# Two LSTMs, a gated scan and a sampled mask in a row: the second LSTM's products repacked to 64 columns, x added through an identity, and a first stage without GpSimd's subtraction

**Profile.** How to read it: one execution, slowest core, us unless ns; L and a number is a source line. 1 busy time by engine, 2 the same in 40 slices (tenths; PEclk the granted TensorE clock), 3 DMA queues, 4 the chain that set the end, 5 groups by cost and what they waited for, 6 DMA issues and landing times. The chain is left out here.

```text
span 7628.8 us, 410562 instructions
## 1 busy us (share of the span) xinstructions
PE 5466.4 (72%) x171584; PEld 4389.8 (58%) x171584; DVE 5606.0 (73%) x36100; ACT 2248.6 (29%) x12975; POOL 789.1 (10%) x2128
## 2 busy tenths in 40 slices
PE   1588888888888888888805667677666777666776
PEld 1466666666666666666604555555555555555555
DVE  7777777777777777777797767667776667777666
ACT  4422222222222222222243222222222222222222
POOL 5100000000000000000001000000000000000000
PEclk5899999999999999999958999999999999999999
DMA  2011111111111111111120000000000000000001
GB/s 89 21 33 34 34 34 33 34 34 30 34 34 34 34 33 34 34 30 34 54 104 2 0 0 0 0 0 0 0 0 0 0 0 0 0 0 0 0 0 44
DMA packets 263705, 167.33 MB, mean 22 GB/s; under 512 B 14192, under 2 KB 252912, under 8 KB 262640
## 3 DMA queue, kind: packets, MB, share of 16 engines
q1 hardware_dynamic: 263664, 166.82, 7.1%
HBM read 44.60 MB, written 24.64 MB: 9 GB/s over the span
## 5 line engine op out<-in xcount | busy, mean ns | idle before, releaser
L464 PE MATMUL q_PA<-scratch,q_H 128*8 128x256 f16 (+1 forms) x32768 | 1258.4, 274 | 1061.4 <-DVE q_H L727 1061.4
L464 PE MATMUL p_PA<-scratch,p_H 128*8 128x256 f16 (+1 forms) x32768 | 1258.2, 274 | 644.8 <-DVE p_H L727 642.0
L464 PEld LDWEIGHTS q_PA<-scratch,q_H 128*8 128x8 f16 (+1 forms) x32768 | 648.1, 90 | 1489.6 <-DVE q_H L727 1349.3
L464 PE MATMUL q_PB<-scratch,q_H 128*8 128x256 f16 (+1 forms) x32768 | 1249.8, 273 | 0.0
L464 PE MATMUL p_PB<-scratch,p_H 128*8 128x256 f16 (+1 forms) x32768 | 1249.8, 273 | 0.0
L464 PEld LDWEIGHTS p_PA<-scratch,p_H 128*8 128x8 f16 (+1 forms) x32768 | 647.8, 90 | 1028.0 <-DVE p_H L727 885.1
L701 DVE STREAM_TRANSPOSE q_GT<-q_PA 128x192 f32<-128x192 f32 (+1 forms) x2048 | 526.4, 295 | 744.8 <-PE q_PA L464 744.8
L701 DVE STREAM_TRANSPOSE p_GT<-p_PA 128x192 f32<-128x192 f32 (+1 forms) x2048 | 517.9, 291 | 494.8 <-PE p_PA L464 494.8
L464 PEld LDWEIGHTS p_PB<-scratch,p_H 128*8 128x8 f16 (+1 forms) x32768 | 835.1, 92 | 59.3
L464 PEld LDWEIGHTS q_PB<-scratch,q_H 128*8 128x8 f16 (+1 forms) x32768 | 834.8, 92 | 59.6
L593 ACT ACTIVATE q_GBA<-q_PREA 128x24 f32<-128x24 f32 x1024 | 194.8, 190 | 1885.4 <-DVE q_PREA L706 1885.4
(11 more groups left out here) (243 smaller groups left out, 9364.3 us busy)
## 6 DMA issues: line engine op xcount, KB each, us to landing
xb<-scratch SPq DMA_DIRECT2D x372, 256.0 KB, 2.9
kept<-p_NORM SPq DMA_DIRECT2D x124, 128.0 KB, 1.9
scratch<-in_x_dram SPq DMA_DIRECT2D x8, 1024.0 KB, 5.6
out_dram<-xa SPq DMA_DIRECT2D x16, 512.0 KB, 5.9
scratch<-kept SPq DMA_DIRECT2D x4, 1984.0 KB, 7.8
xb<-kept SPq DMA_DIRECT2D x3, 1984.0 KB, 21.5
xb<-in_L_cond_Wx_dram SPq DMA_DIRECT2D x8, 384.0 KB, 7.0
xb<-in_L_cond_Wh_dram SPq DMA_DIRECT2D x8, 384.0 KB, 7.0
```

The source lines that it names most:

```text
L464: last = nc.tensor.matmul(half.banks[buf][Q * j:Q * j + rows, 0:GA * Q], H[:, u, k, 0:rows], w16[:, part, k, j, half_cols(half)], start=False,
```

**Starting point.**

- Time, median of 3: 7631.63 us (7630.5 to 7633.14)
- Profiled execution, its own time: 7630.57 us
- Its span in the trace: 7628.8 us, granted clock 0.97
- PE / PEld busy: 5466.4 / 4389.8 us (72% / 58%), 171584 instructions each
- DVE busy: 5606.0 us (73%), 36100 instructions
- ACT / POOL busy: 2248.6 / 789.1 us (29% / 10%)

**Reference program.**

```python
def _L0(x, rv):                                   # one mask for each sequence and feature
    ax = jnp.abs(x)
    pi = jnp.exp(2.0 * ax / jnp.sum(ax, axis=1, keepdims=True))
    cum = jnp.cumsum(pi / jnp.sum(pi, axis=1, keepdims=True), axis=1) + 0.001
    chosen = jnp.sum(cum <= rv[:, None, :], axis=1, keepdims=True)
    return x * (ax >= jnp.take_along_axis(ax, chosen, axis=1))

def _lstm(x, h0, Wx, Wh, b):                      # L1 and L3
    xW = jnp.einsum('ntd,dg->ntg', x, Wx) + b
    def step(carry, xw_t):
        h, c = carry
        a = xw_t + h @ Wh
        i, f, o = (sigmoid(a[:, n * 512:(n + 1) * 512]) for n in range(3))
        c = f * c + i * jnp.tanh(a[:, 1536:])
        h = o * jnp.tanh(c)
        return (h, c), h
    ...

x = x + _L0(x, cond)
x = x + _lstm(x, cond, L1_Wx, L1_Wh, L1_b)
x = x + _L2(x, cond, ...)                         # gates by einsum, then a normalised scan over the tokens
x = x + _lstm(x, cond, L3_Wx, L3_Wh, L3_b)
```

**Change tried.** In the second LSTM a PSUM bank holds one step. The 32 rows of a strip are 4 gates x 2 parts x 4 batch entries. The product of one gate takes a stationary window of 32 columns that is zero except for the 8 of that gate, and 64 columns of weights; all four gates add up in the same 64 columns. A half has 32 such sets (4 chunks of h x 4 gates x 2 weight parts), each on four strips, where it had 8 sets of 256 columns; the transposes read 64 columns for each half. x @ Wx + b is worked in tiles of 128 gate units x 128 columns (32 steps x 4 entries), half a tile a step, kept in a ring as units x tokens, copied by ScalarE into a padded 32-column operand two steps ahead, and added into the bank with 16 f32 products against columns of the identity. Sixteen tiles for the first steps are made before step 0. TensorE's loop body is two steps (eight before), that of VectorE and ScalarE 64 steps. In the first stage the flags are counted by an accumulating compare, and the token whose place equals the count is picked by a second one on VectorE; GpSimd keeps the last multiply only, and the compare of the running sum is put ahead of the reciprocal in VectorE's order.

```diff
...
-            for i in range(2, n_tiles + 3):
-                if i - 2 < n_tiles:
-                    n = i - 2
-                    pool.wait_ge(s["le"], n + 1)
-                    if n >= 2:
-                        pool.wait_ge(s["gat"], n - 1)
-                    nc.gpsimd.tensor_tensor(dd[n % 2], mk[:, n % 2, 0:T], mk[:, n % 2, 1:T + 1], ALU.subtract).then_inc(s["hot"], 1)
-                if i >= 3:
-                    n = i - 3
-                    pool.wait_ge(s["msk"], n + 1)
-                    nc.gpsimd.tensor_tensor(xt(n), xt(n), gm[:, n % 2, :], ALU.mult).then_inc(s["upd"], 1)
...
+            ones = m.one[:].broadcast_to([P, T + 1])
+            nc.vector.tensor_tensor_scan(places[:], ones, ones, -1.0, ALU.mult, ALU.add).then_inc(s["zs"], 1)
+            dve.wait_ge(s["zs"], 6)
...
-                if n >= 2:
-                    dve.wait_ge(s["hot"], n - 1)
-
-                nc.vector.tensor_scalar(mk[:, n % 2, 1:T + 1], pi[n % 2], 0.001, m.cond[:, c, b:b + 1], ALU.add, ALU.is_le).then_inc(s["le"], 1)
+                rv = m.cond[:, c, b:b + 1].broadcast_to([P, T])
+                nc.vector.scalar_tensor_tensor(pi[n % 2], pi[n % 2], 0.001, rv, ALU.add, ALU.is_le, accum_out=col(5, n)).then_inc(s["cnt"], 1)
 
             def mask(n):
-                dve.wait_ge(s["hot"], n + 1)
-                nc.vector.tensor_tensor_reduce(out=dd[n % 2], in0=dd[n % 2], in1=ax[n % 4], scale=1.0, scalar=0.0, op0=ALU.mult,
-                                               op1=ALU.add, accum_out=col(5, n)).then_inc(s["gat"], 1)
+                dve.wait_ge(s["cnt"], n + 1)
+                nc.vector.scalar_tensor_tensor(picked, places[:], col(5, n), ax[n % 4], ALU.is_equal, ALU.mult,
+                                               accum_out=col(6, n)).then_inc(s["gat"], 1)
                 dve.wait_ge(s["gat"], n + 1)
-
-                nc.vector.scalar_tensor_tensor(col(6, n), mk[:, n % 2, T:T + 1], BIG, col(5, n), ALU.mult, ALU.add).then_inc(s["gate2"], 1)
-                dve.wait_ge(s["gate2"], n + 1)
                 if n >= 2:
                     dve.wait_ge(s["upd"], n - 1)
-                nc.vector.tensor_scalar(gm[:, n % 2, :], ax[n % 4], col(6, n), 1.0, ALU.is_ge, ALU.add).then_inc(s["msk"], 1)
+                nc.vector.tensor_scalar(gm[:, n % 2, :], ax[n % 4][:, 0:T], col(6, n), 1.0, ALU.is_ge, ALU.add).then_inc(s["msk"], 1)
...
+def lstm_packed(nc, m, tag, x_all, weights, wh, b, wh_there):
...
+        xh = lambda which: XH[:, which * XH_STEP:(which + 1) * XH_STEP].rearrange("p (s k n) -> p s k n", s=2, k=NC)
+        slot_of = lambda t: (t + 2 * Q - AHEAD_T) % (2 * Q)
+        window = lambda a, k, g: a[:, k, 3 * 2 * B - 2 * B * g:3 * 2 * B - 2 * B * g + Q]
...
+            def h_sets(half):
+                return [(half, k, g, part) for k in range(NC) for g in range(4) for part in range(2)]
+
+            def h_product(half, k, g, part):
+                for j in range(NJ):
+                    at = (half.at + g * NF) * Q
+                    last = nc.tensor.matmul(half.bank[Q * j:Q * (j + 1), 0:NF * Q], window(H, k, g), w16[:, part, k, j, at:at + NF * Q],
+                                            start=False, stop=(k == NC - 1 and g == 3 and part == 1), skip_group_check=True)
+                return last
+
+            def inject(half, slot, first_of_bank=True):
+                for n, c in enumerate(half.ks):
+                    for j in range(NJ):
+                        last = nc.tensor.matmul(half.bank[Q * j:Q * (j + 1), n * Q:(n + 1) * Q], XS[:, slot, c, :],
+                                                m.ident[:, Q * j:Q * (j + 1)], start=(n == 0 and first_of_bank), stop=False, skip_group_check=True)
+                return last
+
+            def x_tile(bank, at, k, columns, first, lasts):
+                for part in range(2):
+                    for xpart in range(2):
+                        last = nc.tensor.matmul(bank, wx16[:, k, part, at], columns(xpart, k),
+                                                start=(first and part == 0 and xpart == 0), stop=(lasts and part == 1 and xpart == 1))
+                return last
+
+            a_sets, b_sets = h_sets(first), h_sets(second)
+            near = len(a_sets) // 2
...
+            for mt in range(MTILES):
+                if mt >= 3:
+                    pe.wait_ge(s["xe"], mt - 2)
+                at = slice(mt * P, (mt + 1) * P)
+                for k in range(NC):
+                    last = x_tile(XB[mt % 3][:, 0:XB_COLS], at, k, lambda xpart, k: xh(1)[:, xpart, k, :], k == 0, k == NC - 1)
+                for k in range(NC):
+                    last = x_tile(XB[mt % 3][:, XB_COLS:XB_COLS + AHEAD_T * B], at, k, lambda xpart, k: XH0[:, xpart, k, :], k == 0, k == NC - 1)
+                last.then_inc(s["xb"], 1)
+            pe.wait_ge(s["xs"], 2)
+            inject(first, 0, False)
+            inject(second, 0, False).then_inc(s["inj"], 1)
+
+            with pe.Fori(0, T // (2 * Q)) as i:
+                with pe.Fori(0, 2) as par:
+                    with pe.Fori(0, MTILES) as mt:
+                        r = pe.snap(i * 2 * MTILES + par * MTILES + mt)
+                        for u in range(PAIR):
+                            now = pe.snap(r * PAIR + (u + 1))
+                            pe.wait_ge(s["h_a"], now)
+                            for h_set in a_sets[:near] + b_sets[:BETWEEN_SETS]:
+                                h_product(*h_set)
+                            pe.wait_ge(s["h_b"], now)
+                            for h_set in a_sets[near:]:
+                                last = h_product(*h_set)
+                            last.then_inc(s["gates_a"], 1)
+                            for h_set in b_sets[BETWEEN_SETS:]:
+                                last = h_product(*h_set)
+                            last.then_inc(s["gates_b"], 1)
+                            if u == 0:
+                                pe.wait_ge(s["xe"], pe.snap(r + MTILES))
+                                pe.wait_ge(s["xlo"], pe.snap(i * 2 + par + 2))
+                            for k in range(2 * u, 2 * u + 2):
+                                last = x_tile(XB[0][:, 0:XB_COLS], bass.ds(mt * P, P), k,
+                                              lambda xpart, k: XH[:, bass.ds(par * XH_STEP + (xpart * NC + k) * XB_COLS, XB_COLS)],
+                                              k == 0, k == NC - 1)
+                            if u == 1:
+                                last.then_inc(s["xb"], 1)
+                            pe.wait_ge(s["xs"], pe.snap(r * PAIR + (u + 2)))
+                            pe.wait_ge(s["tr_a"], now)
+                            inject(first, 1 - u)
+                            pe.wait_ge(s["tr_b"], now)
+                            inject(second, 1 - u).then_inc(s["inj"], 1)
...
+            def keep_tile(mt, bank, at, first_slot, slots):
+                half, g, c = mt // GA, mt % GA // NF, mt % NF
+                return nc.scalar.activation(ring[:, first_slot:first_slot + slots, half * NF + c, g * B:(g + 1) * B],
+                                            bank[:, at:at + slots * B].rearrange("p (t b) -> p t b", b=B), ACT.Identity,
+                                            bias=BX[:, mt:mt + 1])
+
+            def stage_x(slot, t):
+                return nc.scalar.activation(XS[:, slot].rearrange("p c (g s b) -> p s c g b", s=2, b=B)[:, 0],
+                                            ring[:, slot_of(t)].rearrange("p c (g b) -> p c g b", b=B), ACT.Copy)
...
+                        act.wait_ge(s["pre_a"], now)
+                        nc.scalar.activation(first.tanhs, first.pre_gif.rearrange("p (n m) -> p n m", n=3), ACT.Tanh,
+                                             scale=half_scale).then_inc(s["g_a"], 1)
+                        nc.scalar.activation(first.sig_o[:], first.pre_o, ACT.Sigmoid, scale=scale)
+                        act.wait_ge(s["c_a"], now)
+                        nc.scalar.activation(first.tanh_c, first.c, ACT.Tanh, scale=0.5).then_inc(s["tc_a"], 1)
+                        act.wait_ge(s["pre_b"], now)
+                        nc.scalar.activation(second.tanhs, second.pre_gif.rearrange("p (n m) -> p n m", n=3), ACT.Tanh,
+                                             scale=half_scale).then_inc(s["g_b"], 1)
+                        nc.scalar.activation(second.sig_o[:], second.pre_o, ACT.Sigmoid, scale=scale)
+                        act.wait_ge(s["c_b"], now)
+                        nc.scalar.activation(second.tanh_c, second.c, ACT.Tanh, scale=0.5).then_inc(s["tc_b"], 1)
+                        act.wait_ge(s["inj"], now)
+                        stage_x(t % 2, t + 2).then_inc(s["xs"], 1)
+                        if local % PAIR == PAIR - 1:
+                            mt = local // PAIR
+                            act.wait_ge(s["xb"], act.snap(i * 2 * MTILES + (MTILES + par * MTILES + mt + 1)))
+                            if mt == 0:
```

(96 more changed lines are left out.)

253 lines of the change are left out of this document (added).

**Estimate beforehand.** Bound: the second LSTM's closed chain through the second half's h. About 40 us less there, 10 to 20 from loop turns, some 30 from the first stage, 20 more for set-up: about -65 us, 7,565 us, range 7,410 to 7,800.

**Effect.** The edit cost 5.5% of the run time.

The kernel with the change takes 8054.3 us (median of 4, 8050.69 to 8054.66) against 7631.07 us: 1.0554 times the time before, 95% interval 1.0538 to 1.057. It became slower by 423 us, where 65 us less had been forecast.

The account below looks back on a forecast made before the run.

Parts of the forecast that it names:

- The pace: Second LSTM's recurrent products on TensorE: pace follows the columns, so a 64-column product takes 6.9 ns against 27.5 for 256 columns.
- 160 products counted between B's h and the second bank: Second LSTM's step: 64 + 96 short products take 1.10 us, with 0.28 us latency 1.38 us, against 1.27 before.
- the way to the other side: Second LSTM's short products, each with a weight load: at 12 ns, 0.82 us more a step, about 8,400 us; slower given 0.34.
- the step through B's h alone: Second LSTM's closed chain from the second half's h to its next: 3.44 us becomes 3.40, about 40 us less in all.
- fewer turns of VectorE and ScalarE: Second LSTM's loops on these two engines: fewer loop turns may give 10 to 20 us.
- From the second bank's transpose to B's next h: End of the second LSTM's step: the shorter second transpose cuts 2.17 us to about 2.02.
- The first stage gave 29.8 us: First stage: without GpSimd's subtraction and its round trip, about 150 us could shrink by some 30.
- the set-up of the second LSTM: Ahead of the second LSTM's step 0: 16 tiles of x cost an estimated 20 us.
- The products that add x into the banks and work out the tiles of x ahead: Second LSTM on TensorE: injections and x tiles fall into idle time and cost nothing.
- the transposes did shrink: Second LSTM on VectorE: a 64-column transpose takes 0.24 us, not 0.38; the one before the second bank leaves the chain.

**Why the prediction was wrong.**

**The main cause.** Each step of the second LSTM is a closed chain: the recurrent products, which wait for the two halves of h, called A's and B's; the transposes of the two banks; the functions; and the next h. The change makes TensorE issue 280 products a step instead of 80, each with its own weight load, in order to save VectorE some columns of transposes. A short product takes 8.3 to 8.6 ns in a long run, whether it streams 64 columns or 32: with the recurrent products cut to 32 columns the kernel still took 8041 us, and with half as many products of 64 columns 7313 us. The 256 recurrent products of a step take 2.12 us (5992.52 to 5994.64, where the last one starts) to 2.17, where 64 products of 256 columns took 64 x 27.5 ns = 1.76 us, and all of them lie in the closed chain of the step. TensorE's loop of two steps, where there were eight, adds its turns; with four steps of these products the body was loaded anew at every turn, and the kernel took 14,185 us.

**The pace: the step that failed.** The prediction scaled the pace of a 256-column product, 27.5 ns, with the columns, to 6.9 ns. The first 32 products behind a wait take 7.5 ns, and the runs of 64 and 96 that the step is made of 8.3 and more. For the 160 products counted between B's h and the second bank this is 1.36 us for 1.10, 0.26 us a step too little, or some 270 of the 489 us that the forecast was short. The prediction named this as the way to the other side and priced it at 12 ns, which is too much. The Trainium skill, "TensorE: Matmul & The Clock Gate", Back-to-back issue gap, states a floor of about 25 ns from start to start for products of 1 to 64 columns. The trace agrees that there is a floor that the columns do not move, but not with the figure as one for the whole engine: four strips side by side show 8.3 ns from start to start; the 33 ns that this makes within a strip do not contradict it. By the page's figure for every product the step would have taken 256 x 25 ns = 6.4 us and more, by estimate.

**The wrong chain.** The prediction followed the step through B's h alone. In the kernel before, the chain through A's h is equally long: TensorE finishes what A's h released at 6002.64, and B's h had landed at 6002.58. With 256 slow products A's chain is the longer one, but by little: 0.06 us to the first product, 2.17 for all of them, 0.27 until the second bank's transpose begins and 1.24 from there to A's h, measured 3.75 us together (5996.15 to 5999.90) against 3.44 before. Putting 16 more products ahead of B's h changed nothing (8053.7 us). B's chain at the measured pace would be 0.06 + 1.36 + 0.27 + 2.01 = 3.70 us; A's is 0.05 longer.

**The loop turns.** The prediction gave 10 to 20 us to fewer turns of VectorE and ScalarE and did not look at TensorE's, which come every two steps instead of every eight. A step that begins a turn starts its products 0.30 us after A's h instead of 0.06; they then take 2.12 us and not 2.17, and the step takes 3.93 us where the other one takes 3.75. The mean is 3.84, 0.09 more than without a turn. The rest up to 3.88 lies where the outer loops turn: two steps take 8.13 us in place of 7.68 after 32 steps, 8.55 after 64, and the two behind these 8.3 to 8.6, some 2 us in 64 steps and 33 in all; and the first four steps, in part at half the clock, take 10 us more than later ones. In the kernel before, a turn cost 0.13 us every eight steps, 17 us in all: the forecast gain became a small loss. No experiment took a turn away alone, so these shares rest on the timeline.

**The sum.** Against the kernel before, a step grew by 0.42 us: 0.31 from the products in A's chain, net of the shorter transposes, 0.09 from TensorE's two-step turns, and the rest from the long turns and the first steps, net of what turns cost before. Times 1,024 that is 433 us. The other terms make up for most of each other: 30 us less in the first stage, 19 more before the second LSTM's first step, 2 at the end.

**What was right.** From the second bank's transpose to B's next h the prediction put 2.02 us; in the changed kernel it is 2.01 (5994.91 to 5996.92). The first stage gave 29.8 us for 30 forecast, and the set-up of the second LSTM cost 18.7 for 20. The products that add x into the banks and work out the tiles of x ahead do fall into TensorE's idle time: with half as many recurrent products, and all of these in place, the step is 3.12 us.

**Where the gain on VectorE went.** Its busy time fell from 73% to 64% of a longer span, and the transposes did shrink, but the second of them now waits 0.34 us for TensorE in every step. VectorE was not short of throughput; only the latency between bank and h counted, and the change bought 0.16 us of it (2.17 to 2.01) with 0.36 to 0.41 us of products.

**What to carry to other kernels.**

Count the instructions of a step, not only the columns that stream: a matmul cut into short pieces keeps its column count and still gets slower once a piece costs a floor that does not shrink with it, and a run of a few products behind a wait shows a better pace than a long one holds. Where two halves of a step hand over to each other, work out the chain through each, since a balanced pair leaves no slack for either. Before unrolling or cutting inside a loop, count the engine's instructions in the loop body: past a certain size every turn loads it anew, and here bodies of eight and four steps cost 5,800 and 6,100 us, where the two-step turns cost about 90.

**What was not expected of the hardware.**

A loop body of TensorE is kept only up to a size. With two steps (1,184 products and weight loads by the trace, where a step has 296 of each, since the 16 f32 products stand twice) the traffic of the instruction queue q8 over the whole kernel was 0.43 MB; with four steps (2,368) 46 MB and 14,185 us, with eight 42 MB and 13,834 us. The kernel before, with eight steps of 80 products (about 1,300), was on the safe side. The Trainium skill, "Runtime: NRT & Kernel Launch", Instruction fetch mechanics, states room for 2,048 instructions on TensorE, refilled in blocks of 16 KiB; the runs agree with it on both sides, and 42.27 MB in 2,580 packets is 16 KiB for each. With four and eight steps the granted clock fell to 0.5 of full speed, 1.2 GHz, after holes that mostly last 0.6 to 3.6 us, for most of the second LSTM, with a mean there of 0.55 with four steps and 0.57 with eight; the changed kernel held 2.4 GHz there. The holes of the bodies of eight and four steps are 4,323 of the 5,780 and 4,580 of the 6,130 us lost; what the lower clock has of the rest is not separated.

The other instruction queue, q14, carried 0.16 MB before and 2.35 MB with the change, all through the second LSTM, where the bodies of VectorE and ScalarE went to 64 steps. That these are loaded anew as well fits, but no run tests it, and no row says whose queue it is.

The floor does not move with the clock, and at half the clock 64 columns lie above it. With a loop body of eight steps, 64 products of 64 columns took 0.85 us at a granted clock of 0.5 (8003.89 to 8004.74), 13.3 ns each and near to twice the 6.9 ns that scaling by columns gave for the full clock; in the changed kernel, at the full clock, they took 0.54 us (5993.28 to 5993.82), 8.4 ns each. With 32 columns a product, 64 took 0.53 us, 8.3 ns each, at a granted clock of 0.5 (4058.29 to 4058.82) as at full speed (6005.69 to 6006.22).

Whether the 8.3 ns come from issuing two instructions a product or from the weight load stays open: every run kept one weight load for each product. That the floor stays at half the clock speaks for the issue, and the width of the load is hardly it: with loads of 8 to 24 columns, in the kernel before with its products cut in four, 64 products took 0.58 to 0.62 us at 2.4 GHz, 9.0 to 9.6 ns each, no less than the 8.3 to 8.6 with 32.
